# Layer 1 gather: tile numbers stored in the order of use and loaded sixteen at a time, the next group rated from step 0

## The chip, the core and the metric

The kernel runs on one core of a Trainium2 chip. The metric is the time of one execution on the device in microseconds; the lower the better. A core has five engines with instruction streams of their own, which meet through semaphores: PE (TensorE, matrix products), DVE (VectorE), ACT (ScalarE), POOL (GpSimd, which issues the indirect gathers here) and SP (SyncE, which issues plain transfers). Each engine has a sequencer that works off its stream in order.

## The reference

Two layers, each of a graph part and a mixture of experts, on 6250 nodes with 256 features and 206,250 edges. What the change touches is the graph attention of layer 1, with two heads of 128:

```python
h = x @ Wh.T + bh                        # per head, x is the layer norm of the nodes
s_src = h @ ah[:D]; s_dst = h @ ah[D:]
score = s_src[src] + s_dst[dst]
lrelu = where(score > 0, score, ALPHA * score)
e = exp(-lrelu)
row_sum = segment_sum(e, src, num_segments=n)
num = segment_sum(e[:, None] * h[dst], src, num_segments=n)
h_prime = num / row_sum[:, None]         # then elu, and added to the nodes
```

So for every edge a row of 258 numbers (128 and a one for each head) and the two scores is fetched, scaled by e, and summed into the row of its source node.

## The kernel before, in words

An earlier stage sorts the edges by the tile of 128 nodes that their source lies in, and cuts them into 1664 columns of 128 edges. All edges of a column belong to one source tile, whose number stands in `tid` (1 x 1664 int32, in SBUF on one partition). Columns of "near" edges, whose target rows lie in one pair of tiles, come first in `tid` (416 of them), the 1248 "far" ones after them.

`gather_heads` works the columns off in groups of eight (`OCT`): two near (`NEAR_OF`) and six far. Four groups (`RING`) make one turn of a loop, 52 turns in all, 208 groups; the first and the last turn are written out, the others are a loop on every engine (`rounds_of`). The buffers `rows`, `spot`, `turned_spot` and `place` have a place for each of the four groups. For a group the engines do this:

- POOL issues six indirect gathers of 128 rows from the table in DRAM (L2348). It waits for `placed` and, for every second one, until PE has summed the rows of four groups before (L2346 and L2347).
- PE finds the near rows by products with one-hot matrices (`find`, L2521), two finds a group, for the group two ahead. ACT copies them out of PSUM (`copy`, L2482).
- DVE makes the one-hot matrices: `build` (L2395) one spot of 128 x 128 for each column, `turn_spots` (L2385) the turned ones of a group in one instruction, `light` (L2376) those for the near rows.
- PE picks each edge's own source score with the turned spots (`pick`, L2537). For this it must know the tile number of each of the eight columns.
- DVE rates the next group: `rate_own` (L2401) sums the picked parts, `rate_sum` (L2409) adds the score that came with the row, `rate_leaky` (L2414). `rate_sum` waits for the near copy, for the landed gathers and for `rate_own`.
- ACT takes the exponential (L2486), writes the places of a later gather (`point`, L2474) and scales the rows, two instructions a column (L2495).
- PE sums each column with its spot (`total`, L2550) into one of four PSUM banks (`MAINS`), and DVE adds the bank to the tile's rows in `acc` (`add`, L2424). The address needs the tile number, in a register. PE may be four columns ahead of DVE's adds.

DVE's order within a group is written out by hand: eight steps k, each with a `build` for the group two ahead and an `add` of this group, and the other parts at steps `TURN_AT`, `RATE_AT`, `RATE_AT + 1`, `RATE_AT + 2` and `LIGHT_AT`. Tile numbers get into registers through `numbers` (L950, its instructions carry L952): DVE loads two at the start of a group and six at step `TURN_AT`; PE loads two near numbers at the start, and two and six tile numbers behind the first find. Before the loop DVE splits the scores into parts, makes the first spots, and sets `acc` to zero.

Of the kernel before, what the change touches and what calls it, by code (L numbers as in the profile page):

```python
# [26 lines left out]
I32 = mybir.dt.int32  # L27
# [8 lines left out]
NT = -(-N // P)  # L36
# [10 lines left out]
SLOTC = BLOCKS * P  # L47
# [14 lines left out]
NEAR2, NEAR3 = ROUNDS * TWOS * QUAD, ROUNDS * (len(NEARS) - TWOS) * QUAD  # L62
# [887 lines left out]
def numbers(nc, engine, row, start, count, most):  # L950

    _, values = nc.values_load_multi_w_load_instructions(  # L952
        row[0:1, bass.ds(start, count)], engines=[engine], min_val=0, max_val=most,
        skip_runtime_bounds_check_because="the keys hold tiles up to NT")
    return values
# [1276 lines left out]
def gather_heads(nc, sem, ps, bank, c, dram, acc):  # L2232

    with ExitStack() as ctx, stage(nc, sem) as (sem, pool_sem):
# [4 lines left out]
        NEAR_OF, FAR_OF = 2, OCT - 2  # L2239
        HALF = RING // 2 * NEAR_OF  # L2240
        AHEAD = 2
        TURN_AT, RATE_AT, LIGHT_AT = 1, 2, 5
        FIND_AFTER, COPY_AFTER = (1, 3), 1
        rounds = SLOTC // (OCT * RING)
        assert rounds * OCT * RING == SLOTC and NEAR2 == rounds * RING * NEAR_OF
# [19 lines left out]
        rows_in = [pool_sem(f"g_rows_in{q}") for q in range(RING)]  # L2265
        pad_set = sem("g_pad_set")
        acc_set = sem("g_acc_set")
        part_done = sem("g_part_done")
        parts_ready = sem("g_parts_ready")
        hot_ready = sem("g_hot_ready")  # L2270
# [19 lines left out]
        def near_at(i, q):  # L2290
            return i * (RING * NEAR_OF) + q * NEAR_OF

        def far_at(i, q):
            return NEAR2 + (i * (RING * FAR_OF) + q * FAR_OF)
# [1 line left out]
        def column(i, q, k):  # L2296
            return near_at(i, q) + k if k < NEAR_OF else far_at(i, q) + (k - NEAR_OF)

        def tiles_of(engine, row, i, q):
            return (numbers(nc, engine, row, near_at(i, q), NEAR_OF, NT)  # L2300
                    + numbers(nc, engine, row, far_at(i, q), FAR_OF, NT))

        def ahead(i, q, n):
            return (i, q + n) if q + n < RING else (i + 1, q + n - RING)
# [1 line left out]
        with nc.Block() as block:  # L2306
# [46 lines left out]
            @block.vector  # L2353
            def _(dve):

                splits = 0
                left = c["ss"]
                for n in range(SPLIT):
# [20 lines left out]
                def turn_spots(i, q, first):  # L2379

                    dve.wait_ge(src_in[q], i * 32 + 32)
                    if not first:
                        dve.wait_ge(picked, i * RING + (q + 1 - RING))
                    dve.sem_inc(turn, 1)
                    nc.vector.tensor_scalar(turned_spot[:, q, :, :].rearrange("p k n -> p (k n)"), src_rows[:, q, :],  # L2385
                                            pidx[:, 0:1], None, ALU.is_equal).then_inc(turned_ready, 1)
# [7 lines left out]
                def build(i, q, k):  # L2394
                    nc.vector.tensor_scalar(spot[:, q, k, :], iota[:, :], c["src"][:, bass.ds(column(i, q, k), 1)],  # L2395
                                            None, ALU.is_equal).then_inc(spot_ready, 1)
# [15 lines left out]
                def rate_leaky(i, q):  # L2412
                    dve.wait_ge(score_ready, i * RING + (q + 1))
                    nc.vector.scalar_tensor_tensor(leaky[:, q, :, :], score[:, q, :, :], SLOPE, score[:, q, :, :],  # L2414
                                                   ALU.mult, ALU.max).then_inc(leaky_ready, 1)
# [28 lines left out]
                def body(i, first, last):  # L2444
                    for q in range(RING):
                        later, further = ahead(i, q, 1), ahead(i, q, AHEAD)
                        rated = not last or q + 1 < RING
                        coming = not last or q + AHEAD < RING
                        tiles = numbers(nc, mybir.EngineType.DVE, tid, near_at(i, q), NEAR_OF, NT)
                        if coming:  # L2450
                            spot_free(*further, first and q + AHEAD < RING)
                        for k in range(OCT):
                            if k == RATE_AT + 2 and rated:
                                rate_leaky(*later)
                            if k == RATE_AT and rated:
                                rate_own(*later)
                            if coming:
                                build(*further, k)
                            if k == RATE_AT + 1 and rated:
                                rate_sum(*later)  # L2460
                            if k == TURN_AT:
                                if coming:
                                    turn_spots(*further, first and q + AHEAD < RING)
                                tiles = tiles + numbers(nc, mybir.EngineType.DVE, tid, far_at(i, q), FAR_OF, NT)
                            if k == LIGHT_AT and not last:
                                light(i + 1, q // 2, q % 2, False)
                            add(i, q, k, tiles[k], first and q == 0)
                rounds_of(dve, body, rounds)

            @block.scalar  # L2470
# [40 lines left out]
            @block.tensor  # L2511
            def _(pe):
                pe.wait_ge(parts_ready, 1)

                def find(i, q, k, tile, first):
                    pe.wait_ge(hot_ready, i * 4 + (q // 2 * 2 + 2))
                    if not first or q > 0:
                        pe.wait_ge(near_copied, i * RING + q)
                    pe.sem_inc(turn, 1)
                    for t in range(2):  # L2520
                        last = nc.tensor.matmul(  # L2521
                            found_bank[k], hot[:, q // 2, t, q % 2 * NEAR_OF + k, :],
                            T1[:, bass.ds(tile + t, 1), 0:ROW1].rearrange("p a d -> p (a d)"),
                            start=(t == 0), stop=(t == 1))
                    last.then_inc(found, 1)

                def near_tiles(i, q):
                    return numbers(nc, mybir.EngineType.PE, near, near_at(i, q), NEAR_OF, NT - 1)

                def pick(i, q, tiles, first):  # L2530
                    pe.wait_ge(turned_ready, i * RING + (q + 1))

                    if not first or q >= PICKS:
                        pe.wait_ge(own_ready, i * RING + (q + 1 - PICKS))
                    pe.sem_inc(turn, 1)
                    for k in range(OCT):
                        last = nc.tensor.matmul(  # L2537
                            pick_bank[q % PICKS][:, k * SPLIT * 2:(k + 1) * SPLIT * 2], turned_spot[:, q, k, :],
                            parts[:, bass.ds(tiles[k], 1), :, :].rearrange("p a n h -> p (a n h)"),
                            start=True, stop=True)  # L2540
                    last.then_inc(picked, 1)

                def total(i, q, k, first):
                    pe.wait_ge(spot_ready, (i * RING + q) * OCT + (k + 1))
                    pe.wait_ge(scaled, (i * RING + q) * OCT + (k + 1))

                    if not first or q * OCT + k >= MAINS:
                        pe.wait_ge(added, (i * RING + q) * OCT + (k + 1 - MAINS))
                    pe.sem_inc(turn, 1)
                    nc.tensor.matmul(bank[k % MAINS][:, 0:2 * HW], spot[:, q, k, :], rows[:, q, k, 0:2 * HW],  # L2550
                                     start=True, stop=True).then_inc(summed, 1)

                def find_both(i, q, first):
                    at = near_tiles(i, q)
                    for n in range(NEAR_OF):
                        find(i, q, n, at[n], first)

                find_both(0, 0, True)
                for q in range(AHEAD):
                    pick(0, q, tiles_of(mybir.EngineType.PE, tid, 0, q), True)  # L2560
                find_both(0, 1, True)

                def body(i, first, last):
                    for q in range(RING):
                        further = ahead(i, q, AHEAD)
                        coming = not last or q + AHEAD < RING
                        early = first and q + AHEAD < RING
                        if coming:
                            at = near_tiles(*further)
                        for k in range(OCT):  # L2570
                            total(i, q, k, first)
                            if coming and k in FIND_AFTER:
                                n = FIND_AFTER.index(k)
                                find(*further, n, at[n], early)
                                if n == 0:
                                    tiles = tiles_of(mybir.EngineType.PE, tid, *further)
                        if coming:
                            pick(*further, tiles, early)
                rounds_of(pe, body, rounds)
# [172 lines left out]
```

## Time and profile before

| | us |
|---|---|
| median of 3 runs | 5771.47 (5767.92 to 5773.04) |
| the profiled execution | 5776.24 |
| its span, first to last instruction | 5774.1 |
| layer 1 gather, first gather to last add | 3156 to 4910 |
| busy over the span: PE, DVE, ACT, POOL | 3918, 4048, 2681, 3120 |

The profile is one execution with each instruction's engine, start and duration. Matrix products, vector work and gathers count as busy; register, branch and semaphore instructions don't, they belong to the engine's sequencer, shown as DVEq or PEldq. The idle time before an instruction is put down to what ended it: a semaphore of another engine, or "issue", where nothing in the profile shows a reason. TensorE's granted clock is 2.4 GHz (1.00) throughout the stage.

### The profile page before, as it was taken

The numbers are of one execution on the slowest core, as the hardware profiler recorded it, in microseconds if no ns is written. First come the engines' busy times: TensorE is split into PE (matmuls) and PEld (weight loads), VectorE is DVE, ScalarE is ACT, GpSimd is POOL, SyncE is SP. The second block draws the span as 40 slices with busy tenths as digits, with TensorE's granted clock in tenths as the row PEclk, the third lists the DMA queues.
The fourth block names the chain that finished last, engine by engine and source line by source line (L and its number), as shares of the span: only waits on it lengthen the run. The fifth ranks groups of instructions, "written<-read, shape, count | busy, mean of one in ns | idle before, by whom it ended". The sixth has DMA issues, their size and how long they took to land. (4 is left out here: it accounts for less than half of the span.)

```text
span 5774.1 us, 116956 instructions
## 1 busy us (share of the span) xinstructions
PE 3918.2 (68%) x18163; PEld 3020.5 (52%) x18164; DVE 4047.7 (70%) x10788; ACT 2680.9 (46%) x7855; POOL 3120.4 (54%) x2979
## 2 busy tenths in 40 slices
PE   0244212989998999966986777777777777259990
PEld 0233112666666666765874555555555555246660
DVE  7999986777777777763447777777777777543338
ACT  6645433333333333332442666666666666313331
POOL 2423444777777777753221777777777776242220
PEclk9855555999999999977997999999999999569995
DMA  5000001344434334333446444444444443633346
GB/s 104 6 17 18 6 0 54 116 114 116 112 113 111 112 111 113 108 107 105 116 103 199 121 118 120 120 117 120 120 117 120 118 120 102 220 119 92 93 93 185
DMA packets 414833, 602.75 MB, mean 104 GB/s; under 512 B 110757, under 2 KB 319577, under 8 KB 414265
## 3 DMA queue, kind: packets, MB, share of 16 engines
q0 software_dynamic: 135312, 372.43, 22.3%
q1 hardware_dynamic: 262328, 206.80, 15.1%
q10 hardware_dynamic: 16976, 21.50, 1.1%
q14 instruction: 186, 1.52, 0.1%
q8 instruction: 31, 0.51, 0.0%
HBM read 505.90 MB, written 97.45 MB: 104 GB/s over the span
## 5 line engine op out<-in xcount | busy, mean ns | idle before, releaser
L2348 POOL DMA_INDIRECT X<-table,g_place x1248 | 1254.8, 1005 | 477.0 <-issue 274.7
L1040 POOL DMA_INDIRECT b_rows<-table,b_place x1144 | 1106.2, 967 | 408.9 <-issue 337.8
L2550 PE MATMUL ps<-X 128*128 128x258 f32 x3328 | 864.7, 392 | 497.7 <-ACT X L2495 370.2
L2495 ACT ACTIVATE X<-X,g_e 128x129 f32<-128x129 f32 x3328 | 1015.2, 391 | 0.1
L1195 PE MATMUL ps<-b_rows,b_spot 128*128 128x256 f32 x3328 | 899.0, 395 | 102.1 <-DVE X L1067 91.6
L2550 PEld LDWEIGHTS ps<-X 128*128 128x128 f32 x3328 | 578.8, 189 | 686.3 <-issue 602.9
L2424 DVE TENSOR_TENSOR acc<-acc,ps 128x258 f32 x1664 | 703.2, 423 | 285.7 <-issue 152.6
L1067 DVE TENSOR_TENSOR X<-X,ps 128x256 f32 x1664 | 699.2, 420 | 265.6 <-PE ps L1195 112.6
L1889 PE MATMUL ps<-m_W,e_hT 128*128 x2616 | 766.0, 423 | 7.5 <-DVE e_z L1828 6.2
L1195 PEld LDWEIGHTS ps<-b_rows,b_spot 128*128 128x128 f32 x3328 | 609.7, 194 | 306.5 <-issue 233.5
L1132 ACT ACTIVATE b_rows<-ps,first_w 128x256 f32<-128x256 f32 x520 | 246.3, 474 | 939.3 <-PE ps L1175 932.3
L560 POOL TENSOR_TENSOR mark<-keys 128x832 f32<-128x832 f32 (+2 forms) x130 | 340.4, 2619 | 572.9 <-DVE keys L642 572.9
L1175 PE MATMUL ps<-first_T,b_hot 128*128 x2288 | 607.9, 393 | 53.7 <-DVE b_hot L1057 33.3
L2395 DVE TENSOR_SCALAR X<-iota,edge_src 128x128 f32<-128x128 f32 x1664 | 488.5, 294 | 127.5 <-PE ps L2550 126.4
L1799 POOL DMA_INDIRECT dram_back<-e_y,e_slot x218 | 211.3, 969 | 672.2 <-DVE e_slot L1820 356.6
L1889 PEld LDWEIGHTS ps<-m_W,e_hT 128*128 128x128 f32 x2616 | 456.3, 191 | 118.7 <-issue 79.4
L1175 PEld LDWEIGHTS ps<-first_T,b_hot 128*128 128x128 f32 x2288 | 428.5, 195 | 167.8 <-issue 102.7
L1049 DVE TENSOR_SCALAR b_spot<-iota,edge_src,first_w 128x128 f32<-128x128 f32 x1144 | 418.6, 366 | 122.1 <-issue 73.3
L2521 PE MATMUL ps<-T,g_hot 128*128 x1664 | 441.3, 388 | 10.7 <-DVE g_hot L2376 9.9
L1828 DVE COPY e_z<-ps 128x256 f32<-128x256 f32 (+1 forms) x322 | 167.1, 519 | 363.1 <-PE ps L1889 363.1
L1855 ACT ACTIVATE e_hT<-ps,e_B 128x128 f32<-128x128 f32 x872 | 260.6, 366 | 279.5 <-PE ps L1877 279.5
L2521 PEld LDWEIGHTS ps<-T,g_hot 128*128 128x128 f32 x1664 | 310.2, 191 | 72.8 <-issue 22.8
(302 smaller groups left out, 5134.9 us busy)
## 6 DMA issues: line engine op xcount, KB each, us to landing
e_xb<-dram_sent SPq DMA_DIRECT2D x218, 129.0 KB
c_yr<-dram_back SPq DMA_DIRECT2D x98, 256.0 KB, 3.1
X<-table,g_place POOLq DMA_INDIRECT x1248
g_src_rows<-sorted_src SPq DMA_DIRECT2D x208, 96.0 KB
b_rows<-table,b_place POOLq DMA_INDIRECT x1144
b_near_rows<-near_rows SPq DMA_DIRECT2D x130, 128.0 KB
m_W<-in_L_ffn_w_dram ACTq DMA_DIRECT2D x2, 8192.0 KB
e_last_b<-in_L_ffn_b_dram SPq DMA_DIRECT2D x114, 128.0 KB, 4.7
```

What stands on the lines that cost most here:

```text
L1040: nc.gpsimd.indirect_dma_start(rows[:, n % SLOTS, k, :], None, dram["table0"][:, :], bass.IndirectOffsetOnAxis(place[:, j, k:k + 1], 0)).t ...
L1049: nc.vector.tensor_scalar(spot[:, FARS[j] % SLOTS, k, :], iota[:, :], c["src"][:, bass.ds(g, 1)], c["w"][:, bass.ds(g, 1)], ALU.is_equal, ...
L1067: nc.vector.tensor_tensor(at, at, sum_ps[k], ALU.add).then_inc(added, 1)
L1175: last = nc.tensor.matmul(found_ps[k], hot[:, d % HOTS, t, k, :], T0[:, bass.ds(tiles[d][k] + t, 1), :].rearrange("p a d -> p (a d)"), sta ...
L1195: nc.tensor.matmul(sum_ps[k], spot[:, n % SLOTS, k, :], rows[:, n % SLOTS, k, :], start=True, stop=True).then_inc(summed, 1)
L1889: last = nc.tensor.matmul(psZ[s][:, 0:widths[n + 1]], hT[:, s, k, :], W[n][:, bass.ds(expert, 1), k, :].rearrange("p a f -> p (a f)"), sta ...
L2348: nc.gpsimd.indirect_dma_start(rows[:, q, k, :], None, dram["table1"][:, :], bass.IndirectOffsetOnAxis(place[:, q, k:k + 1], 0)).then_inc( ...
L2395: nc.vector.tensor_scalar(spot[:, q, k, :], iota[:, :], c["src"][:, bass.ds(column(i, q, k), 1)], None, ALU.is_equal).then_inc(spot_ready, 1)
L2424: nc.vector.tensor_tensor(at, at, bank[k % MAINS][:, 0:2 * HW], ALU.add).then_inc(added, 1)
L2495: made = nc.scalar.activation(rows[:, q, k, h * HW:(h + 1) * HW], rows[:, q, k, h * HW:(h + 1) * HW], ACT.Copy, scale=e_[:, q, k, h:h + 1])
L2521: last = nc.tensor.matmul(found_bank[k], hot[:, q // 2, t, q % 2 * NEAR_OF + k, :], T1[:, bass.ds(tile + t, 1), 0:ROW1].rearrange("p a d - ...
L2550: nc.tensor.matmul(bank[k % MAINS][:, 0:2 * HW], spot[:, q, k, :], rows[:, q, k, 0:2 * HW], start=True, stop=True).then_inc(summed, 1)
```

## The change

The three constants move `turn_spots` from step 1 to step 2 and the rating from steps 2, 3, 4 to steps 0, 1, 2. In steps with both, `build` now comes ahead of `rate_own`. Before everything else of the stage, DVE puts `tid` into the order in which the columns are worked off, by two copies into the still unused `acc` and one back. DVE then loads sixteen tile numbers at the start of every second group, and PE eight in one load in place of two and six.

```diff
-        TURN_AT, RATE_AT, LIGHT_AT = 1, 2, 5
+        TURN_AT, RATE_AT, LIGHT_AT = 2, 0, 5
...
-        def tiles_of(engine, row, i, q):
-            return (numbers(nc, engine, row, near_at(i, q), NEAR_OF, NT)
-                    + numbers(nc, engine, row, far_at(i, q), FAR_OF, NT))
+        in_order = acc[0:1, :, :].rearrange("p t d -> p (t d)")[:, 0:SLOTC].bitcast(I32)
+
+        def tiles_of(engine, i, q, octs):
+            return numbers(nc, engine, tid, i * (RING * OCT) + q * OCT, octs * OCT, NT)
...
+                by_oct = in_order.rearrange("p (o k) -> p o k", k=OCT)
+                nc.vector.tensor_copy(by_oct[:, :, 0:NEAR_OF], tid[0:1, 0:NEAR2].rearrange(
+                    "p (o k) -> p o k", k=NEAR_OF)).then_inc(order_set, 1)
+                nc.vector.tensor_copy(by_oct[:, :, NEAR_OF:OCT], tid[0:1, NEAR2:SLOTC].rearrange(
+                    "p (o k) -> p o k", k=FAR_OF)).then_inc(order_set, 1)
+                dve.wait_ge(order_set, 2)
+                nc.vector.tensor_copy(tid[0:1, :], in_order).then_inc(order_set, 1)
+                dve.wait_ge(order_set, 3)
...
-                        tiles = numbers(nc, mybir.EngineType.DVE, tid, near_at(i, q), NEAR_OF, NT)
+                        if q % 2 == 0:
+                            tiles = tiles_of(mybir.EngineType.DVE, i, q, 2)
...
                             if k == RATE_AT + 2 and rated:
                                 rate_leaky(*later)
+                            if coming:
+                                build(*further, k)
                             if k == RATE_AT and rated:
                                 rate_own(*later)
-                            if coming:
-                                build(*further, k)
                             if k == RATE_AT + 1 and rated:
                                 rate_sum(*later)
-                            if k == TURN_AT:
-                                if coming:
-                                    turn_spots(*further, first and q + AHEAD < RING)
-                                tiles = tiles + numbers(nc, mybir.EngineType.DVE, tid, far_at(i, q), FAR_OF, NT)
+                            if k == TURN_AT and coming:
+                                turn_spots(*further, first and q + AHEAD < RING)
                             if k == LIGHT_AT and not last:
                                 light(i + 1, q // 2, q % 2, False)
-                            add(i, q, k, tiles[k], first and q == 0)
+                            add(i, q, k, tiles[q % 2 * OCT + k], first and q == 0)
...
                 pe.wait_ge(parts_ready, 1)
+                pe.wait_ge(order_set, 3)
...
-                                    tiles = tiles_of(mybir.EngineType.PE, tid, *further)
+                                    tiles = tiles_of(mybir.EngineType.PE, *further, 1)
```

## Rows read from the trace of the kernel before

**Rows 1.** Busy time of each engine (and instructions) from 3184 to 4900 us.

```profile
core 0: us, PE busy (x) PEld busy (x) DVE busy (x) ACT busy (x) POOL busy (x), PEclk, DMA share, GB/s
3184.00:4900.00 1716.00, 1229.11 (x6597) 954.35 (x6596) 1309.02 (x4324) 1147.77 (x3916) 1233.50 (x1227) 1.00 0.46 118
```

**Rows 2.** The adds of line 2424 alone, their busy time and count in one stretch.

```profile
3300.00:4636.00 1336.00, 540.68 (x1280) 1.00 0.46 119
```

**Rows 3.** Who waited for whom, 3184 to 4900 us: total us, times, longest.

```profile
PE ps L2550 <- ACT X L2495: 368.9, 280, 1.7
POOL X L2348 <- PE ps L2550: 201.8, 353, 1.1
DVE acc L2424 <- issue: 152.6, 214, 0.9
```

**Rows 4.** DVE in order of time: start us, length us, line, idle before and releaser.

```profile
4005.14 0.42 DVE L2424 TENSOR_TENSOR acc<-acc,ps 128x258 f32 x1
...
4005.79 0.42 DVE L2424 TENSOR_TENSOR acc<-acc,ps 128x258 f32 x1
...
4007.09 0.42 DVE L2424 TENSOR_TENSOR acc<-acc,ps 128x258 f32 x1
...
4007.63 0.80 DVE L2385 TENSOR_SCALAR g_turned_spot<-g_src_rows,pidx 128x1024 bf16<-128x1024 uint8 x1
4009.33 0.42 DVE L2424 TENSOR_TENSOR acc<-acc,ps 128x258 f32 x1 [0.90 <-issue]
...
4010.39 0.42 DVE L2424 TENSOR_TENSOR acc<-acc,ps 128x258 f32 x1 [0.32 <-PE ps L2550]
...
4011.14 0.42 DVE L2424 TENSOR_TENSOR acc<-acc,ps 128x258 f32 x1
...
4012.14 0.42 DVE L2424 TENSOR_TENSOR acc<-acc,ps 128x258 f32 x1 [0.29 <-PE ps L2550]
...
4013.07 0.41 DVE L2424 TENSOR_TENSOR acc<-acc,ps 128x258 f32 x1
```

**Rows 5.** Loads of numbers (ns min/median/max, first and last start); last row: four, layer 0.

```profile
L952 DVEq TENSOR_LOAD <-edge_tid x1: 527/527/527, 4005.9 to 4005.9; - x1
L952 DVEq TENSOR_LOAD <-edge_tid x1: 1410/1410/1410, 4007.6 to 4007.6; - x1
L952 DVEq TENSOR_LOAD <-edge_tid x1: 828/828/828, 3999.8 to 3999.8; - x1
...
L952 PEldq TENSOR_LOAD <-edge_near x1: 542/542/542, 4004.8 to 4004.8; - x1
...
L952 PEldq TENSOR_LOAD <-edge_tid x1: 1466/1466/1466, 4007.5 to 4007.5; - x1
...
L952 DVEq TENSOR_LOAD <-edge_tid x281: 339/345/603, 985.5 to 1999.4; - x141
```

**Rows 6.** PE in order of time, the third and fourth tile of the same group.

```profile
4009.45 1.11 PE L2550 MATMUL ps<-X 128*128 128x258 f32 x4 [1.67 <-ACT X L2495]
```

**Rows 7.** POOL's gathers by line: 3190 to 4886 us, then 3165 to 3183 us.

```profile
L2348 POOL DMA_INDIRECT X<-table,g_place x1221 | 1228.0, 1006 | 468.6 <-issue 267.1 <-PE ps L2550 201.5
...
L2348 POOL DMA_INDIRECT X<-table,g_place x15 | 14.3, 954 | 4.6 <-issue 4.6
```

**Rows 8.** Instructions on one partition, lines 738 and 740: ns, start, form.

```profile
L738 DVE TENSOR_SCALAR edge_tid<-ps x1: 1879/1879/1879, 968.5 to 968.5; 1x1664 int32<-1x1664 int32 x1
...
L740 DVE TENSOR_SCALAR edge_near<-ps x1: 687/687/687, 970.4 to 970.4; 1x520 int32<-1x520 int32 x1
```

**Rows 9.** The start of the stage in order of time: DVE's first lights.

```profile
3158.88 1.67 DVE L2376 TENSOR_SCALAR g_hot<-g_near_rows,pidx 128x512 f32<-128x512 uint16 x4 [2.03 <-DMA g_near_rows<-near_rows]
```

**Rows 10.** All gathers of line 2348: ns min/median/max, first and last start.

```profile
L2348 POOL DMA_INDIRECT X<-table,g_place x1248: 948/955/1412, 3156.3 to 4886.7; - x179
```

**Rows 11.** DMA issues on the page: KB each, median us from issue to landing.

```profile
e_last_b<-in_L_ffn_b_dram SPq DMA_DIRECT2D x114, 128.0 KB, 4.7
```

**Rows 12.** The end of the stage in order of time: last leaky, last add.

```profile
4900.86 0.17 DVE L2414 SCALAR_TENSOR_TENSOR g_leaky<-g_score 128x16 f32<-128x16 f32 x1
...
4909.55 0.42 DVE L2424 TENSOR_TENSOR acc<-acc,ps 128x258 f32 x1 [0.23 <-DVE acc L2424]
```

More of the change, by code:

```diff
@@ L2267, in gather_heads @@
         acc_set = sem("g_acc_set")
+        order_set = sem("g_order_set")
         part_done = sem("g_part_done")
@@ L2559, in _ @@
                 for q in range(AHEAD):
-                    pick(0, q, tiles_of(mybir.EngineType.PE, tid, 0, q), True)
+                    pick(0, q, tiles_of(mybir.EngineType.PE, 0, q, 1), True)
                 find_both(0, 1, True)
```

## The prediction

> **What bounds the kernel now.** I read the busy times of the layer 1 gather first, since the change touches nothing else [rows 1]. From 3184 to 4900 us DVE is busy 1309, POOL 1234, PE 1229 and ACT 1148 of 1716 us: no engine is full, so something that is not counted as busy holds them. The stage is regular: 1280 adds, 160 groups of eight tiles, in 1336 us [rows 2], so a group takes 8.35 us and the 208 groups some 1730 us of the kernel's 5774. The table of waits tells who is late [rows 3]: PE idles 369 us until ACT has scaled a tile, DVE idles 153 us for "issue", that is for nothing that a semaphore shows, and POOL idles 202 us until PE has used the rows of an older group.
>
> The names of these waits mislead, and DVE in order of time shows why [rows 4]. Where only a build lies between two adds, the next add starts 0.65 us later (4005.14, 4005.79). The add after that comes 1.30 us later (4007.09), and the next one 2.24 us later (4009.33), though all that DVE does between is a build and a turned spot of 0.80 us; its last 0.90 us are "issue". In these gaps its sequencer loads tile numbers into registers [rows 5]: two numbers at 4005.9 (0.527 us) and six at 4007.6 (1.410 us). Every second group the six take 0.828 us. DVE gets through no other instruction in that time. PE does the same: its six cost 1.466 us, and PE then starts its third tile at 4009.45 after 1.67 us idle, put down to ACT [rows 6]; yet in the rows the load ends at about 4009.0 and PE starts right behind it. So the loads on DVE and PE set the pace, and the waits on each other follow from them.
>
> How far is the next bound? POOL issues six gathers a group. From 3190 to 4886 us it did 1221 of them, 1.006 us each, with 468.6 us idle [rows 7]. Where nothing held it (3165 to 3183 us) the idle time was 4.6 us over 15, 0.305 each. So POOL alone needs 6 x (1.006 + 0.305) = 7.87 us a group. **POOL is only 6% behind the present pace, and no change on DVE or PE can pass it.** That is the cap on the gain.
>
> **The change, part by part.**
>
> *Loads on DVE.* For two groups it now makes four: 0.527 + 1.410 + 0.527 + 0.828 = 3.29 us. The change makes one, of sixteen numbers. No row shows that size. The rows give: two numbers 0.53, four in layer 0 0.345 (median of 281), six 1.41 or 0.83 [rows 5]. The six differ only by where they start: the slow ones at a multiple of four numbers, the fast ones two past one, so these end at a multiple of four. What fits all: a fixed 0.09, each single number (1.41 - 0.53) / 4 = 0.22, and an aligned block of four 0.25 when the load comes out even at its end; two singles and a block give 0.78 beside the 0.83 measured. In the new order sixteen start and end at a multiple of sixteen: four blocks, **1.09 us**. The lower bound is one block, 0.34; the upper is sixteen singles, 0.09 + 16 x 0.22 = 3.6 us. I take 1.09, since the row of four aligned numbers is the nearest in kind.
>
> The Trainium skill speaks against this part: "Runtime: NRT & Kernel Launch", section "Instruction fetch mechanics", says of loads into registers that each register costs some 200 ns even in bulk. By it sixteen would take an estimated 3.2 us. It is said of loads from HBM, these come from SBUF; the six at 1.41 us agree with it, the four at 0.345 us don't.
>
> *DVE's group without loads.* The spacings of the adds give it [rows 4]: plain 0.65; with the sum over own numbers or with the score 0.74 (4009.33 to 4010.39 less its 0.32 of waiting, and 4010.39 to 4011.14); with leaky 0.71 (1.00 less 0.29); with a light 0.93. The turned spot adds its 0.75 to 0.80. In the new order own falls in step 0, the score in 1, leaky and the turned spot in 2, the light in 5, and four plain ones are left: 0.74 + 0.74 + 1.47 + 0.93 + 4 x 0.65 = 6.48 us. A load costs its length and 0.12 more (1.30 - 0.65 = 0.65 for 0.527). So DVE needs 6.48 + (1.09 + 0.12) / 2 = **7.1 us a group**, 0.8 us under POOL. The same count for the present loads gives about 7.8 (0.65 at the start, 153 / 208 = 0.7 us of "issue" behind step 1); the 0.55 us up to 8.35 are waits for PE.
>
> *Loads on PE.* Two and six (0.53 + 1.47 or 0.83) become one of eight: 0.09 + 2 x 0.25 = 0.59 us, bounds 0.34 and 0.09 + 8 x 0.22 = 1.85. It sits between the first find and the third tile, where the array has 1 us of queued find work to cover it. PE is busy 5.9 us a group [rows 1], and with its near numbers (0.54, kept) and half a load it comes to 6.8 us.
>
> *Rating from step 0.* The three small instructions cost the same in any step. What they wait for: the picks of the next group (PE does these at the end of the group before, so they are there), ACT's copy of the near rows (a scaling of two tiles and a copy, some 2 us, behind the leaky of the group before, 7 us earlier), and the landed rows. These are early now: POOL waits for PE, three groups ahead. What is queued behind the new wait in step 1 is all of DVE's stream: seven builds, seven adds, the turned spot, and through them PE and POOL. ACT gets its work two steps, 1.5 us, earlier; it is busy 5.55 us a group, so it is nobody's bound, and this part alone earns little in the middle of the stage.
>
> *The order.* Three copies on one partition at the start of the stage, of 416, 1248 and 1664 numbers. Rows of that kind: 1664 int32 in 1.88 us, 520 in 0.69 [rows 8], so 0.6 + 1.5 + 1.9 = 4 us at most. DVE sits idle 2.0 us there until the near rows land [rows 9], which hides half. The other 2 us delay DVE and PE, not POOL: it issues its first 24 gathers without asking anyone, until 3187 us. I cost it at nothing; were POOL not the bound it would cost 2 to 4 us.
>
> *What is late next.* With DVE at 7.1, PE at 6.8 and ACT at 5.6, POOL uses up its lead of some three groups and then runs without a gap from its first gather. Its idle time falls from 468.6 to 1221 x 0.305 = 372 us: **-96 us**. At the end, POOL now finishes its last gather at 4887.7 [rows 10] and the last add ends at 4910.0, 22.3 us later. As the bound it leaves only: landing (between nothing and 4.7, the slowest landing the page shows [rows 11]; I take 2, about half), 0.7 for the rating, and what now lies between the last leaky (4900.86) and the last add's end, 9.1 us [rows 12]: 12 us. **-10 us**. Sum: 5774.1 - 96 - 10 = 5668 us of span. The median of the runs lies 2.6 us below the profiled span (5771.5), so 5665 us.
>
> *POOL's own price* is the least sure term. Issuing a gather takes 0.954 us where DVE has only a memset to do (3165 to 3183 us), 1.006 us on average beside the loop, and 1.41 us at worst [rows 7, 10]; the mean surplus is 0.052 x 6 = 0.31 us a group, and I put it on the turned spot and the light, the only wide instructions of DVE's loop. The new order moves the turned spot and ties DVE's phase to POOL's, so the surplus may come out anywhere from 0 to some 0.7 us (both hits in each group): 7.55 to 8.25 us a group, 5600 to 5740 us. I keep 0.31, what it is over a thousand chance meetings.
>
> That this surplus is a lock fits the Trainium skill, "SBUF — State Buffer", section "Who interferes with whom": DVE in its two-port modes shuts POOL out of the shared ports while the instruction runs. By it a full hit costs POOL up to the whole turned spot; the worst here costs 0.46.
>
> **The rivals.**
>
> *The load by single numbers (slower).* Mechanism: the block of four works only for loads of exactly four, and sixteen cost 3.6 us, in one piece before step 0 of every second group. DVE then needs 6.48 + 3.72 / 2 = 8.34 us by itself, and PE's eight at 1.85 us are no cheaper than its 0.53 and 1.15 now, so its waits of up to 0.55 us stay: 8.35 to 8.9 us a group, +0 to +114 us, with the order +4: about 5830 us. For it: the six at 1.41. Against it: the 0.83, which needs a block inside a longer load. It decides from a load of 2.6 us on (8.35 = 6.48 + x / 2 + 0.55). The page's 200 ns a register, by its estimate of 3.2 us, would land in this rival.
>
> *DVE and PE keep the pace.* The load costs some 2 us and half of the waits for PE stay: 6.48 + 1.06 + 0.4 = 7.95 to 8.15 us, -40 to -80 us: 5690 to 5730. It shows as waits of DVE on PE and POOL still idle for PE.
>
> *POOL as bound with more surplus.* As worked out above: up to 5740.
>
> *It does nothing.* The load lands near 2.9 us and the gain at PE is eaten by it: 5771 +- 11 us.
>
> **How the numbers follow.** The forecast (POOL bound, surplus between 0.1 and 0.5): 0.62, 5625 to 5705 us. Less surplus: 0.05. The two half-gains: 0.18, to 5740. Nothing, within 0.2% (12 us, about what a measurement of this kernel can tell from no change): 0.06. Slower: 0.09. Faster by more than that: 0.85. The range that leaves out 2 in 10: 5625 to 5735.
>
> **What would show it.** Right: one DVE load of about 1.1 us for two groups and none elsewhere; DVE's "issue" well under its 153 us; PE's eight near 0.6 us; POOL's idle time near 0.305 a gather with hardly any wait for PE; a group at 7.9 us; a new wait of DVE in front of the score, for landed rows, of some 0.7 us a group; the last gather at about 4792 us. Wrong: a load above 2.6 us, POOL still waiting for PE, or gathers dearer than 1.05 us on average.

## The result and the profile after

| | before | after |
|---|---|---|
| median of the runs, us | 5771.53 | 5677.11 (5673.31 to 5681.00) |
| ratio to before | 1 | 0.9838, interval 0.9822 to 0.9853 |
| span of the profiled execution, us | 5774.1 | 5671.0 |

The kernel is 94 us faster; 5665 us was forecast. The lines of the stage have moved by some ten in the new source. First the loads of tile numbers (line 952) from 3184 to 4900 us, ns min/median/max.

```profile
L952 PEldq TENSOR_LOAD <-edge_near x205: 541/547/562, 3183.7 to 4785.3; - x103
L952 PEldq TENSOR_LOAD <-edge_tid x205: 587/592/608, 3185.3 to 4786.9; - x103
L952 DVEq TENSOR_LOAD <-edge_tid x103: 1096/1099/1112, 3191.7 to 4792.6; - x103
```

Sixteen numbers cost 1.10 us and eight 0.59, as worked out, against the four loads of [rows 5]. POOL's gathers by line, 3190 to 4780 us, and all of them with first and last start:

```profile
L2350 POOL DMA_INDIRECT X<-table,g_place x1210 | 1221.2, 1009 | 368.7 <-issue 322.7 <-PE ps L2560 46.0
...
L2350 POOL DMA_INDIRECT X<-table,g_place x1248: 950/957/1504, 3151.9 to 4790.4; - x179
```

POOL's idle time is 0.305 us a gather, as where nothing holds it in [rows 7], and a gather costs 1.009 us (1.006 before). So far this is the profile that was forecast. The waits of the other engines, 3184 to 4800 us:

```profile
PE ps L2560 <- ACT X L2504: 169.0, 180, 1.3
...
DVE acc L2434 <- PE ps L2560: 149.2, 250, 1.2
DVE X L2405 <- PE ps L2560: 121.7, 92, 1.6
...
DVE acc L2434 <- issue: 4.6, 26, 0.4
...
DVE g_score L2419 <- DMA X<-table,g_place: 1.3, 2, 0.7
```

DVE's "issue" before adds is gone (153 us in [rows 3]). But the last row contradicts the cause given: were POOL the bound, DVE would wait for landed rows in every group, some 0.7 us each. It waited twice, 1.3 us in all. Its adds waited for PE 149 us instead.

The row of the builds (line 2405) must be read with care. It too names PE, but most of its 121.7 us are the loads of sixteen:

```profile
3801.95 0.28 DVE L2405 TENSOR_SCALAR X<-iota,edge_src 128x128 f32<-128x128 f32 x1 [1.50 <-PE ps L2560]
```

The load before this build started at 3800.5 and took 1.10 of these 1.50 us. Such gaps come once in two groups: 92 are put down to PE, 10 more to "issue", beside 103 loads. So the time of the loads hasn't left the profile, it has changed its name.

The adds alone, and the engines in two single turns of the loop (four groups each):

```profile
3300.00:4600.00 1300.00, 557.93 (x1324) 0.96 0.48 126
...
3929.19:3959.45 30.26, 25.82 (x128) 18.91 (x129) 25.00 (x85) 22.50 (x76) 23.25 (x23) 1.00 0.52 129
3897.59:3929.19 31.60, 27.25 (x128) 20.20 (x128) 24.98 (x85) 22.48 (x76) 24.28 (x24) 0.95 0.51 124
```

1324 adds in 1300 us are 7.85 us a group (8.35 in [rows 2]). The columns of the turns are PE, PEld, DVE, ACT, POOL, then the granted clock of TensorE. A turn at full clock takes 30.26 us, 7.57 a group; one in which the clock was at 1.2 GHz for a stretch takes 31.60. The trace has 42 such stretches in the 51 turns between the first and the last, and none in the same part of the kernel before. The prediction has no term for this.

### The profile page after: what moved, and what is told of

The parts are those of the page before. It is cut to its first block and busy times, and to the rows that moved or that the text cites. A ratio compares the mean times of both kernels' runs of the same rounds, so it can differ in the third digit from the quotient of the medians.

```text
span 5671.0 us, 115940 instructions
## 1 busy us (share of the span) xinstructions
PE 4071.3 (72%) x18163; PEld 3083.6 (54%) x18164; DVE 4030.5 (71%) x10791; ACT 2692.4 (47%) x7855; POOL 3129.4 (55%) x2979
## 5 line engine op out<-in xcount | busy, mean ns | idle before, releaser
L2560 PE MATMUL ps<-X 128*128 128x258 f32 x3328 | 934.6, 408 | 235.2 <-ACT X L2504 169.0
L2560 PEld LDWEIGHTS ps<-X 128*128 128x128 f32 x3328 | 591.5, 196 | 470.9 <-issue 386.7
L2405 DVE TENSOR_SCALAR X<-iota,edge_src 128x128 f32<-128x128 f32 x1664 | 475.1, 286 | 134.4 <-PE ps L2560 121.7
L2531 PE MATMUL ps<-T,g_hot 128*128 x1664 | 475.6, 411 | 11.0 <-DVE g_hot L2386 10.1
L2531 PEld LDWEIGHTS ps<-T,g_hot 128*128 128x128 f32 x1664 | 332.9, 205 | 83.9 <-issue 29.6
```

The lines of the kernel that those rows point to most:

```text
L2531: last = nc.tensor.matmul(found_bank[k], hot[:, q // 2, t, q % 2 * NEAR_OF + k, :], T1[:, bass.ds(tile + t, 1), 0:ROW1].rearrange("p a d - ...
```

## Experiments

Ratios are to the kernel before, with which each run shared its chip; intervals are 95%. Times are medians.

**Which half of the change pays: the loads alone.**

```diff
-        TURN_AT, RATE_AT, LIGHT_AT = 2, 0, 5
+        TURN_AT, RATE_AT, LIGHT_AT = 1, 2, 5
```

> The order and the loads (sixteen on DVE, eight on PE) as in the changed kernel, the rating and the turned spot at their old steps. My theory, that the loads set the pace: DVE needs some 7.1 us a group, POOL becomes the bound at 7.9, 5665 to 5695 us. Rival, that the early rating frees ACT and through it PE: most of the gain is missing, above 5730 us.

Measured: 5655.6 us, 0.9790 (0.9773 to 0.9806). The loads bring all of the gain and a little more than the whole change, whose interval begins where this one is over. It is 9 us under the range that I had set. The adds, and POOL's row of waits (3184 to 4780 us):

```profile
3300.00:4600.00 1300.00, 563.08 (x1340) 0.97 0.50 128
...
POOL X L2350 <- issue: 295.9, 971, 0.3
```

7.76 us a group, and no gap of POOL above 0.3 us. A gather cost 0.99 us here, against 1.009 in the changed kernel, so POOL alone needs 6 x (0.99 + 0.305) = 7.77 us a group.

**The other half: the rating and the turned spot alone**, on the kernel before.

```diff
-        TURN_AT, RATE_AT, LIGHT_AT = 1, 2, 5
+        TURN_AT, RATE_AT, LIGHT_AT = 2, 0, 5
...
-                            if k == RATE_AT and rated:
-                                rate_own(*later)
                             if coming:
                                 build(*further, k)
+                            if k == RATE_AT and rated:
+                                rate_own(*later)
```

> Only the three constants and the order of build and rate_own; tid and all loads as before. My theory: DVE still loses 0.53 and 1.41 or 0.83 us a group to loads and PE the same, 5740 to 5775 us, POOL still idle for PE by over 100 us. Rival (early rating frees the chain): 5700 us or less.

Measured: 5781.0 us, 1.0008 (0.9998 to 1.0018). No gain, and 6 us above the range. ACT's wait for the leaky fell, from 486.7 us in the kernel before to 267.0 in the same stretch (3184 to 4660 us), but nearly all of that it lost again to a new wait for PE's finds:

```profile
ACT g_e L2486 <- DVE g_leaky L2414: 267.0, 176, 1.9
...
ACT X L2482 <- PE ps L2521: 194.4, 166, 1.9
```

ACT starts on the next group sooner and then stands before the copy of near rows that PE hasn't found yet.

**DVE's load of sixteen with PE's two and six.**

```diff
+        def tiles_split(engine, i, q):
+            at = i * (RING * OCT) + q * OCT
+            return numbers(nc, engine, tid, at, NEAR_OF, NT) + numbers(nc, engine, tid, at + NEAR_OF, FAR_OF, NT)
...
-                                    tiles = tiles_of(mybir.EngineType.PE, *further, 1)
+                                    tiles = tiles_split(mybir.EngineType.PE, *further)
```

> The changed kernel, but PE loads its tile numbers as two and six from the new order. The six now always start two past a multiple of eight, so by my rule each costs 0.83 us, never 1.4. PE then loses 0.53 + 0.83 instead of 0.59, with 1 us of finds to cover it: 5675 to 5700 us. Rival, that PE's loads hold the pair of engines: a group stays above 8.1 us, 5720 us or more.

Measured: 5826.8 us, 1.0089 (1.0072 to 1.0106), slower than before the change. **And PE's load of eight with DVE's two and six.**

```diff
-                        if q % 2 == 0:
-                            tiles = tiles_of(mybir.EngineType.DVE, i, q, 2)
+                        at = i * (RING * OCT) + q * OCT
+                        tiles = numbers(nc, mybir.EngineType.DVE, tid, at, NEAR_OF, NT)
...
+                            if k == TURN_AT:
+                                tiles = tiles + numbers(nc, mybir.EngineType.DVE, tid, at + NEAR_OF, FAR_OF, NT)
...
-                            add(i, q, k, tiles[q % 2 * OCT + k], first and q == 0)
+                            add(i, q, k, tiles[k], first and q == 0)
```

> The changed kernel, but DVE loads two numbers at the start of a group and six at the step of the turned spot, both from the new order; PE loads eight. The six cost 0.83 us by my rule and lie beside the turned spot. DVE: 6.48 + 0.65 + about 0.3 = 7.4 to 7.7 us a group, under POOL: 5670 to 5700 us. Rival, that DVE's two stops a group are what costs: 8.1 us a group or more, 5725 us.

Measured: 5814.6 us, 1.0067 (1.0050 to 1.0084), slower too. The loads of PE in the first kernel (ns min/median/max, both sizes in one row; half of them are twos):

```profile
L952 PEldq TENSOR_LOAD <-edge_tid x410: 544/1042/1486, 3187.8 to 4939.6; - x137
```

and those of DVE in the second:

```profile
L952 DVEq TENSOR_LOAD <-edge_tid x411: 523/549/1432, 3187.4 to 4929.0; - x137
```

In the old place of the numbers every second six cost 0.83 us. Here each six starts two past a multiple of eight, and by duration they fall into one heap: all of PE's lie between 1.46 and 1.49 us, all of DVE's between 1.40 and 1.43. So I had the two kinds of six exchanged: those from a multiple of four are the cheap ones. To put the numbers in order of use and go on reading them as two and six on one engine makes that engine's loads dearer than before, and the kernel 40 to 50 us slower than before.

For the first of the two the clock plays no part: it was at 1.00 from 3184 to 4940 us. The second had a granted clock of 0.90 from 3184 to 4930 us, with two stretches at 1.2 GHz in nearly every turn, 99 in all. At 1.34 us each, their price in the changed kernel, these 57 more stretches would be an estimated 76 us of the 137 that it lies above the changed kernel. No run parts the sixes from the clock there.

**The price by start and size, by itself:** eighteen loads of 1 to 16 numbers ahead of the loop, such as

```diff
+                nc.values_load_multi_w_load_instructions(tid[0:1, 2:8], engines=[mybir.EngineType.DVE], ...)
```

> The changed kernel with eighteen more loads on DVE ahead of its loop, on lines of their own, of 1 to 16 numbers from starts 0, 1, 2 and 4; the values are not used. My rule (0.09, 0.22 for each single number, 0.25 for each aligned four, and fours only where the load ends on a multiple of four): one 0.31, two 0.53, three 0.75, four from 0 0.34, four from 2 or 1 0.97, six from 0 1.41, six from 2 0.78, eight from 0 or 4 0.59, eight from 1 or 2 1.85, twelve 0.84, sixteen from 0 1.09, sixteen from 1 or 2 3.6 us. Rival, that a block ends the load wherever it fits: six from 0 would be 0.78 and eight from 2 1.2. The time of the kernel grows by some 17 us at the start of the stage at most, part of it hidden behind POOL's first gathers.

Measured: 5686.9 us in one run, and nothing on the question: the trace has none of the eighteen loads. (Nothing used their values, which is probably why.) The question went to the next run.

**Every load from one past a multiple of four.**

```diff
+        ordered = sb("ordered", [1, SLOTC + 1], I32)
...
-            return numbers(nc, engine, tid, i * (RING * OCT) + q * OCT, octs * OCT, NT)
+            return numbers(nc, engine, ordered, i * (RING * OCT) + q * OCT + 1, octs * OCT, NT)
...
-                nc.vector.tensor_copy(tid[0:1, :], in_order).then_inc(order_set, 1)
+                nc.vector.tensor_copy(ordered[0:1, 1:SLOTC + 1], in_order).then_inc(order_set, 1)
```

> The changed kernel with the ordered numbers kept one place further on, so that every load of sixteen and eight starts at one past a multiple of four. By my rule the sixteen cost 3.6 us and the eight 1.85: DVE 6.48 + 1.86 = 8.34 us a group at least, POOL idle again, 5771 to 5885 us, most likely 5830. Rival, that the number of loads matters and not their length: 5670 to 5700 us.

```profile
L952 PEldq TENSOR_LOAD <-g_ordered x206: 1930/1937/1973, 3182.3 to 5159.0; - x103
...
L952 DVEq TENSOR_LOAD <-g_ordered x103: 3602/3612/3647, 3196.8 to 5165.9; - x103
```

Measured: 6051.1 us, 1.0474 (1.0457 to 1.0492). The prices are near those of the rule, 3.61 us for 3.6 and 1.94 for 1.85; the time is far above the range of 5771 to 5885. One place of offset in SBUF costs some 370 us against the changed kernel, 1.8 us a group, where the two loads themselves grew by 2.5 / 2 + 1.35 = 2.6 us a group. The 5830 us had allowed for 0.7. Part of the rest is again the clock: it was at 0.93 from 3184 to 5160 us, with 84 stretches at 1.2 GHz in place of 42. How large a part, no run shows.

**Is POOL the bound: five gathers in the changed kernel.**

```diff
+                            if k == OCT - 1:
+                                continue
                             nc.gpsimd.indirect_dma_start(
...
-                            made = nc.scalar.activation(rows[:, q, k, h * HW:(h + 1) * HW],
-                                                        rows[:, q, k, h * HW:(h + 1) * HW], ACT.Copy,
+                            given = (T1[:, q, h * HW:(h + 1) * HW] if k == OCT - 1
+                                     else rows[:, q, k, h * HW:(h + 1) * HW])
+                            made = nc.scalar.activation(rows[:, q, k, h * HW:(h + 1) * HW], given, ACT.Copy,
```

(`rows_in`, the semaphore of landed rows, is waited for at 16 x 5 in place of 16 x 6.)

> The changed kernel with five gathers a group in place of six (the last column of each group is scaled from a tile of the table in SBUF instead, so its sums are of other rows). POOL needs 5 x 1.31 = 6.6 us. If POOL is the bound of the changed kernel, a group falls to what DVE and PE need, 7.1 to 7.5 us: 5520 to 5600 us. Rival, that DVE, PE and ACT hold the changed kernel at 7.85 us by themselves and POOL only keeps up: 5660 to 5675 us.

Measured: 5673.3 us, 0.9826 (0.9809 to 0.9842); the changed kernel has 0.9838. The rival holds. POOL had 371 us to spare, and a group still took 7.82 us:

```profile
POOL X L2352 <- PE ps L2563: 371.0, 297, 4.9
...
3300.00:4600.00 1300.00, 560.50 (x1330) 0.96 0.44 110
```

So DVE, PE and ACT need the changed kernel's pace by themselves, not the 7.1 us of the prediction; POOL, at 6 x (1.009 + 0.305) = 7.88, merely runs at the same one. The granted clock is 0.96 here too, with 38 stretches at 1.2 GHz.

**Five gathers in the kernel before,** the same edit.

> The same five gathers in the kernel before. POOL is not its bound by my theory: 5765 to 5772 us, within 0.1% of before. Rival, that POOL already held it: 5700 us or less.

Measured: 5776.9 us, 1.0002 (0.9992 to 1.0011). POOL was not its bound.

**Five gathers with the loads alone.**

> The order and the loads alone, old steps for rating and turned spot, with five gathers a group (the last column is scaled from a tile of the table in SBUF, so its sums are of other rows). With six gathers this order ran at 7.78 us a group, and POOL had no gap above 0.31 us. If POOL holds it there, five gathers bring it below: 5590 to 5640 us. Rival, that DVE, PE and ACT need 7.78 us in this order too: 5650 to 5660 us.

Measured: 5640.5 us, 0.9766 (0.9749 to 0.9782), at the edge of the range: 1356 adds in 1300 us, 7.67 us a group.

```profile
3300.00:4600.00 1300.00, 570.46 (x1356) 0.97 0.44 112
```

With six gathers it was 7.76. So in this order POOL may hold the kernel, by no more than 0.1 us a group (the intervals of the two touch); right behind it come the others. Against five gathers in the changed kernel (5673.3) the early rating and the later turned spot cost 33 us, 0.16 us a group, with POOL out of the question. The trace has 26 stretches at 1.2 GHz in place of 38, so an estimated half of the 33 us (12 x 1.34 = 16) is the clock.

**What holds DVE and PE: near numbers four at a time,** in the changed kernel with five gathers.

```diff
-                        if coming:
-                            at = near_tiles(*further)
+                        if coming and q % 2 == 0:
+                            both = numbers(nc, mybir.EngineType.PE, near, near_at(*further), 2 * NEAR_OF, NT - 1)
+                        at = both[q % 2 * NEAR_OF:(q % 2 + 1) * NEAR_OF]
```

> The changed kernel with five gathers, as before, and PE's near numbers loaded four at a time every second group in place of two in every group: 0.34 in place of 2 x 0.54 us, in the stretch in which PE has neither a column nor a find under way. If PE's serial stretch between two groups holds the changed kernel at 7.83 us, a group gets 0.2 to 0.4 us shorter: 5590 to 5635 us. Rival, that DVE's own steps hold it: 5665 to 5675 us as with two at a time.

Measured: 5541.1 us, 0.9593 (0.9577 to 0.9609), 132 us under the same kernel with two at a time: 0.63 us a group, where I had expected 0.2 to 0.4. The surplus is the clock, which now has no stretch at 1.2 GHz in the loop. A turn at full clock with two near numbers at a time, and one with four:

```profile
3932.49:3962.76 30.27, 25.86 (x128) 18.92 (x129) 25.04 (x84) 22.50 (x76) 19.59 (x21) 1.00 0.47 112
```

```profile
3902.12:3930.97 28.85, 25.80 (x128) 18.97 (x129) 24.93 (x85) 22.51 (x76) 19.20 (x21) 1.00 0.48 120
```

So at the same clock the load is worth 1.42 us a turn, 0.36 us a group or 74 us of the kernel, as expected. The 38 stretches that are gone come to about 51 us at 1.34 each, and the two together to 125 of the 132 us. PE in order of time in the stretch between two groups, in the kernel with five gathers and two near numbers in every group:

```profile
4051.15 0.34 PE L2550 MATMUL ps<-g_parts,g_turned_spot 128*128 x8
4052.64 1.12 PE L2563 MATMUL ps<-X 128*128 128x258 f32 x4 [1.15 <-ACT X L2508]
```

and in the new one, before a group without a load:

```profile
3992.49 1.07 PE L2550 MATMUL ps<-g_parts,g_turned_spot 128*128 x8
3993.82 1.12 PE L2563 MATMUL ps<-X 128*128 128x258 f32 x4 [0.26 <-ACT X L2508]
```

PE's idle time between the picks and the first column of a group is 0.97 us in the median with the load of two, 0.78 with the load of four and 0.26 in a group without a load. The profile puts it down to ACT, but the change in PE's own loads alone moved it. Where the load is, DVE stands too: its first add of a group came 0.78 us late (4062.09 in the run with five gathers). Now the pace is close to DVE's own. The adds alone, and the wait of the adds for PE from 3184 to 4660 us:

```profile
3300.00:4600.00 1300.00, 607.86 (x1445) 1.00 0.47 120
...
DVE acc L2436 <- PE ps L2563: 24.8, 101, 0.8
```

1445 adds in 1300 us are 7.20 us a group, where the prediction has 7.1, and the wait of DVE's adds for PE is 25 us where it was 145 (to 4780 us) in the kernel with two.

**Which move costs: the turned spot back at step 1,** rating early.

```diff
-        TURN_AT, RATE_AT, LIGHT_AT = 2, 0, 5
+        TURN_AT, RATE_AT, LIGHT_AT = 1, 0, 5
```

> The changed kernel with the turned spot back at step 1, the rating at steps 0 to 2. It parts the 21 us that the moves cost over the loads alone: if the turned spot's step costs them (its meetings with POOL's gathers), 5650 to 5665 us; if the early rating does, 5670 to 5685 us.

Measured: 5710.0 us, 0.9889 (0.9872 to 0.9905). Neither range: worse than both. The early rating costs some 54 us with the turned spot at step 1 (against 5655.6), and the later turned spot gives 33 of them back. In this run POOL had gaps of up to 1 us again, and the clock stood lower than in any other with these loads (0.94 from 3184 to 4660 us): 56 stretches at 1.2 GHz, against 31 with the loads alone. At 1.34 us each the 25 more would be an estimated 33 of the 54 us. Why an early rating brings more of them, the rows don't settle.

**Near numbers four at a time with the loads alone,** six gathers: the edit of the last but one, on the kernel of the first.

> The order and the loads alone, with PE's near numbers four at a time, six gathers. If POOL is the bound of the loads alone, nothing changes: 5645 to 5660 us. If PE's stretch is, 5590 to 5635 us. Either way a candidate for the best kernel.

Measured: 5651.5 us, 0.9790 (0.9773 to 0.9806). PE's stretch is shorter and the time the same. Here DVE does wait for landed rows (all of line 2419):

```profile
  DMA X<-table,g_place: 50.5, 57
```

With the limit of DVE and PE moved to 7.2 us, POOL at 7.77 is the bound that the prediction had put there. The adds show POOL's lead being used up, in three early turns and then in the rest:

```profile
3199.16:3285.00 85.84, 40.38 (x96) 1.00 0.51 133
3376.98:4743.94 1366.96, 592.37 (x1408) 0.95 0.50 128
```

A group took 7.15 us there at first, DVE's pace, and 7.77 later, POOL's. This kernel and the loads alone are the fastest that compute everything, 0.5% under the changed one.

## Why the prediction was right, and where it wasn't

The change gained its time where the prediction said, in the loads. That the total came out at 5677 us for 5665 was in part luck: the pace of DVE and PE, put 0.7 us a group too low, in truth lay right beside that of POOL, from which the sum was made.

**The loads.** Right in what they do and in their size: 1.10 us for 1.09, 0.59 for 0.59, and with an offset of one 3.61 for 3.6. Wrong in the rule behind them. I had said that the slow sixes start at a multiple of four, and had invented a condition on the end of a load to save the rule. The rows gave only the times of the sixes, not their starts; I had worked these out for the wrong groups. With the starts exchanged no condition is needed: from a multiple of four the times fit a load that goes by fours and then by singles (six: 0.09 + 0.25 + 0.44 = 0.78 for 0.83), from one or two past it (no other start was run) by singles alone. For sixteen and eight aligned numbers both rules give the same, so the prediction didn't suffer; the expectations of the two half-changes did. They missed by 115 us and more, the second one in part by the clock.

**The Trainium skill's 200 ns a register** ("Runtime: NRT & Kernel Launch", section "Instruction fetch mechanics") is said of loads from HBM. From SBUF it fits here the loads that don't start at a multiple of four: 3.61 / 16 = 0.23 us. For aligned ones the measurement decides: 1.10 / 16 = 0.07 us, from SBUF.

**DVE's group.** 7.1 us forecast, 7.20 measured once nothing else stood in its way.

**PE's group: the step that failed.** I summed PE's busy time and its loads to 6.8 us and compared that with DVE's 7.1, as if each engine needed only its own sum. But the four banks allow PE four columns of lead. In the stretch between groups PE does the picks, the near load of 0.54 us that the prediction "kept", and the first column one after the other, and DVE's first add of the group comes late. With one such load for two groups in place of two, a group takes 7.20 us at full clock in place of 7.57. So this overlap was worth 0.36 us a group. A second term was missing: TensorE's clock, at 1.00 in the rows of before, which was taken to stay. Its stretches at 1.2 GHz cost about 0.25 us a group (38 x 1.34 / 208 with five gathers). So DVE and PE together needed 7.20 + 0.36 + 0.25, close to the 7.82 us that were measured, and not 7.1.

**POOL as the bound.** Its own price was right (7.88 for 7.87 us), and so were its idle time, the end of the stage (from the last gather's end at 4791.4 to the last add's at 4804.1, 12.7 us for 12) and the total. It was not the bound: five gathers changed nothing. Two limits, 7.82 and 7.88, lie so close that the time came out right with the wrong one named. That is luck, and it hangs on the clock: at full clock DVE and PE need 7.57 us, under POOL's 7.88. The prediction's own sign against it stood in the profile after, the missing wait for landed rows.

**The early rating.** "Earns little" was too kind: together with the moved turned spot it costs 21 us by the medians and 28 by the ratios (0.9838 against 0.9790).

**The order and the slower rival.** What the three copies cost at the start was not measured by itself. The slower rival named the right mechanism; its price was too low: at 3.61 us a load the kernel took 6051 us, not 5830, and why is only argued: PE's eight were not covered by its finds, and the clock had twice as many stretches at 1.2 GHz.

## What to carry to other kernels

Count an engine's register loads as work that stops its whole stream: the profile shows them as "issue", or as a wait for the other engine in a pair that trades buffers. Start them at a multiple of four numbers, make them long, and keep them out of the stretch in which the partner uses up its lead. And when a sum names a bound, check the wait that this bound must cause: if it is missing, another limit stands at the same place, and relieving the named one brings nothing. Last, compare the granted clock of two runs before putting their whole difference down to the edit: here it was two fifths of one of them.

## What the runs showed of the hardware

TensorE's granted clock was 1.00 from 3184 to 4900 us of the kernel before (0.99 over the whole stage, 3156 to 4910 us). In the changed kernel it was 0.96 from 3184 to 4780 us. It fell to 1.2 GHz 42 times in 51 turns, and a turn with one such stretch was 1.34 us longer than one without, 31.60 against 30.26 us. Together that is about 42 x 1.34 = 56 us, more than half of the gain again. What makes it fall, these runs don't settle. It isn't PE's work per turn alone: with near numbers four at a time and five gathers PE did the same 25.8 us of work in turns of 28.85 us, and the clock stayed at full speed through the loop. With near numbers four at a time and six gathers, where the turns are longer again because POOL holds them, it was back at 0.95 (3376.98 to 4743.94 us).

A gather took 0.95 us to issue by itself, and up to 1.50 beside the turned spot. All 195 gathers above 1.05 us in the changed kernel's stage ran while a turned spot or a light did. The mean was 1.009 us when POOL had no gaps left, and 0.99 with the loads alone, so the surplus of 0.3 us a group could be carried over from the kernel before as an estimate (0.33 and 0.2).
